# Third attention: biases for the maxima added by VectorE, biases turned in transpose mode, band products in column tiles

### Which function is being tuned?

```python
scores = jnp.einsum('bhqd,bhkd->bhqk', Q, K) / SCALE
idx = _rel_idx(s)                       # clip(k - q, -128, 128) + 128
rel_k = pek[idx]
scores = scores + jnp.einsum('bhqd,qkd->bhqk', Q, rel_k) / SCALE
causal = jnp.tril(jnp.ones((s, s), dtype=bool))
scores = jnp.where(causal[None, None], scores, -jnp.inf)
attn = jax.nn.softmax(scores, axis=-1)
out = jnp.einsum('bhqk,bhkd->bhqd', attn, V)
rel_v = pev[idx]
out = out + jnp.einsum('bhqk,qkd->bhqd', attn, rel_v)
out = out.transpose(0, 2, 1, 3).reshape(b, s, D)
return out @ Wo.T
```

### What was edited?

VectorE adds the biases of both heads to the scores in PSUM by one `tensor_tensor`, then takes both maxima; the keys' constant rows are set to minus one (`MINUS_ONES`), so the maxima need no negation. In `turned_scores` the biases come first, turned by a matmul with `is_transpose=True`, and the product of keys and queries is accumulated onto them. `s_ps` becomes a ring of four single banks. The band products are computed for a whole quad, in four column tiles of 32 by groups of four queries, into `o_ps` ahead of `attend`; one mask operation for a quad reads 512 elements instead of two of 1024.

```diff
-    BAND, ATTEND_AT = 5, 8
+    BAND_AT, ATTEND_AT = 9, 11
...
-        st_ps, s_ps, o_ps = s.ps("st_ps", [P, 3, S]), s.ps("s_ps", [P, 2, 2, S]), s.ps("o_ps", [P, S])
+        st_ps, s_ps, o_ps = s.ps("st_ps", [P, 3, S]), s.ps("s_ps", [P, 4, S]), s.ps("o_ps", [P, S])
...
                 for par in range(2):
-                    pe.matmul(out[:, par, 0:w], cols(QS, KR6, b % 2, par, g, j * P, P), cols(KS, KR6, b % 2, par, g, 0, w),
-                              start=True, stop=False, skip_group_check=True)
-                for par in range(2):
-                    last = pe.matmul(out[:, par, w - ww:w], ident[:], BIAS[:, k % SLOTS_R, TB * par + j, 2 * P - ww:2 * P],
-                                     start=False, stop=True, skip_group_check=True)
-                last.then_inc(scores_ready, 1)
+                    pe.matmul(out[par][:, 0:w], cols(QS, KR6, b % 2, par, g, j * P, P), cols(KS, KR6, b % 2, par, g, 0, w),
+                              start=True, stop=True, skip_group_check=True).then_inc(scores_ready, 1)
...
+                    pe.matmul(st_ps[:, e % 3, q0:q0 + P], BIAS[:, k % SLOTS_R, TB * par + kb, P:2 * P], ident[:],
+                              start=True, stop=False, is_transpose=True, skip_group_check=True)
+                    if kb + 1 < TB:
+                        pe.matmul(st_ps[:, e % 3, q0 + P:q0 + 2 * P], BIAS[:, k % SLOTS_R, TB * par + kb + 1, 0:P], ident[:],
+                                  start=False, stop=False, is_transpose=True, skip_group_check=True)
...
+            def band(T, half):
+                if half == 0:
+                    pe.wait_ge(probs_ready, 16 * (T + 1))
+                    if T >= 1:
+                        pe.wait_ge(o_copied, T)
                 row = list(PTS[:].ap[0])
-                for g in range(8):
+                for g in range(4 * half, 4 * half + 4):
                     for i in range(2):
...
+                        for c in range(4):
+                            first = probs(T, 0, 0, i * P + 16 * g + 4 * c, 4)
+                            moving = bass.AP(first.tensor, first.offset, [row, [(3 * TB + 1) * P, 4], [4 * P, TB - i], [1, 4]])
+                            o = o_ps[32 * c:32 * c + 32, 64 * g + 4 * i:64 * g + 4 * i + 4]
+                            to = bass.AP(o.tensor, o.offset, [list(o.ap[0]), [4 * TB, 4], [4, TB - i], [1, 4]])
+                            y = (252 if i == 0 else 124) - 16 * g - 4 * c
+                            last = pe.matmul(to, Z[:, y * HD:(y + 4) * HD], moving, start=(i == 0), stop=True, skip_group_check=True)
...
             def attend(T, kb):
                 if kb == 0:
-                    pe.wait_ge(probs_ready, 16 * (T + 1) - 2 * (TB - 1))
                     pe.wait_ge(vr_ready, T + 1)
-                    if T >= 1:
-                        pe.wait_ge(o_copied, T)
...
+                    pe.wait_ge(band_copied, T + 1)
...
-                    dve.wait_ge(scores_ready, a + 1)
-                    dve.tensor_reduce(NM[:, k % 2, j, :], s_ps[:, ring["s", a] % 2, :, 0:(j + 1) * P], AX.X, ALU.max, negate=True).then_inc(max_ready, 1)
+                    w, ww = (j + 1) * P, min((j + 1) * P, 2 * P)
+                    if j == 0:
+                        dve.wait_ge(bias_loaded[k % SLOTS_R], 16 * len(BIAS_WINDOWS) * (k // SLOTS_R + 1))
+                    dve.wait_ge(scores_ready, 2 * a + 2)
+                    at = ring["s", 2 * a] % 4
+                    both = s_ps[:, at:at + 2, w - ww:w]
+                    dve.tensor_tensor(both, both, BIAS[:, k % SLOTS_R].rearrange("p (h j) c -> p j h c", h=2)[:, j, :, 2 * P - ww:2 * P], ALU.add)
+                    dve.drain()
+                    dve.tensor_reduce(NM[:, k % 2, j, :], s_ps[:, at:at + 2, 0:w], AX.X, ALU.max).then_inc(max_ready, 2)
```

More of the change, by code:

```diff
@@ L105, in host_constants @@
     lane = np.arange(P)[:, None]
-    c["band_mask"] = (lane // HD == 15 - np.arange(16)[None, :]).astype(np.float32)
-    c["band_sum"] = (lane % HD == np.arange(32)[None, :]).astype(np.float32)
+    c["band_mask"] = (lane % 32 // HD == 3 - np.arange(4)[None, :]).astype(np.float32)
+    c["band_sum"] = ((lane // 32 == np.arange(P)[None, :] // 32) & (lane % HD == np.arange(P)[None, :] % 32)).astype(np.float32)
     c["tile_idx"] = np.broadcast_to(np.arange(TILES, dtype=np.float32), (P, TILES)).copy()
@@ L429, in _ @@
                 VR, BIAS, base, KS = blank
-                dve.memset(KS[:, 0, :].bitcast(F32), TWO_ONES).then_inc(blanked, 1)
-                dve.memset(KS[:, 1, :].bitcast(F32), TWO_ONES)
+                dve.memset(KS[:, 0, :].bitcast(F32), MINUS_ONES).then_inc(blanked, 1)
+                dve.memset(KS[:, 1, :].bitcast(F32), MINUS_ONES)
                 dve.memset(VR[:], 0.0)
@@ L498 @@
 STEPS = 8 * NQ
+MINUS_ONES = float(np.array([0xBF80BF80], np.uint32).view(np.float32)[0])
 TWO_ONES = float(np.array([0x3F803F80], np.uint32).view(np.float32)[0])
@@ L952, in relative_heads @@
         MT = s.sb("MT", [4, 2, S], BF16)
-        VB = spare[:, 0:4 * S].rearrange("p (h f) -> p h f", h=4)
+        VB = spare[:, 0:2 * S].rearrange("p (a f) -> p a f", a=2)
         RS = spare[:, 4 * S:8 * S].rearrange("p (a h c) -> p a h c", a=2, c=P)
-        st_ps, s_ps, o_ps = s.ps("st_ps", [P, 3, S]), s.ps("s_ps", [P, 2, 2, S]), s.ps("o_ps", [P, S])
+        st_ps, s_ps, o_ps = s.ps("st_ps", [P, 3, S]), s.ps("s_ps", [P, 4, S]), s.ps("o_ps", [P, S])
         loaded = [s.sem("loaded0"), s.sem("loaded1")]
@@ L981, in relative_heads @@
             k = pair_of(t, MAKE)
-            if k is not None:
[L983 to L991, removed]
+            for par in range(2):
+                if k is not None:
+                    ring["r", 2 * k + par] = n
+                    n += 1
+            for par in range(2):
+                if 0 <= t + LEAD_R < STEPS_R:
+                    ring["s", 2 * (t + LEAD_R) + par] = n
+                    n += 1
+            k = pair_of(t, MINUS)
+            if k is not None:
+                ring["m", k] = n
+                n += 2
         users = {r: key for key, r in ring.items()}
         def freed(kind, k):
-            return {"r": rel_copied, "s": max_ready, "m": mt_copied, "b": band_copied}[kind], k + 1
+            return {"r": rel_copied, "s": max_ready, "m": mt_copied}[kind], k + 1
         def cols(t, rows, buf, par, g, lo, n):
@@ L1024, in _ @@
                 if k is not None:
-                    sp.wait_ge(rel_copied, k + 1)
+                    sp.wait_ge(rel_copied, 2 * k + 2)
                     if k >= SLOTS_D:
@@ L1046, in _ @@
                     load(b + 2)
-                T = quad_of(t, ATTEND_AT + 5)
+                T = quad_of(t, ATTEND_AT + TB)
                 if T is not None:
@@ L1069, in slot @@
                 r = ring[kind, k]
-                if r >= 2:
-                    pe.wait_ge(*freed(*users[r - 2]))
-                return s_ps[:, r % 2, :, :]
+                if r >= 4:
+                    pe.wait_ge(*freed(*users.get(r - 4, users[(r - 4) // 2 * 2])))
+                return s_ps[:, r % 4, :]
             def relative(k):
@@ L1076, in relative @@
                 pe.wait_ge(loaded[b % 2], 16 * 4 * (b // 2 + 1))
-                out = slot("r", k)
+                out = [slot("r", 2 * k + par) for par in range(2)]
                 for j in range(TB):
                     for par in range(2):
-                        last = pe.matmul(out[:, par, j * P:(j + 1) * P], cols(QS, KR6, b % 2, par, g, j * P, P), rel_k[64 * par:64 * par + KR6, :],
+                        last = pe.matmul(out[par][:, j * P:(j + 1) * P], cols(QS, KR6, b % 2, par, g, j * P, P), rel_k[64 * par:64 * par + KR6, :],
                                          start=True, stop=True, skip_group_check=True)
-                last.then_inc(rel_ready, 1)
+                        if j == TB - 1:
+                            last.then_inc(rel_ready, 1)
             def scores(a):
@@ L1086, in scores @@
                 b, g = k // 8, k % 8
[L1087 to L1090, removed]
+                w = (j + 1) * P
+                out = [slot("s", 2 * a + par) for par in range(2)]
                 for par in range(2):
-                    pe.matmul(out[:, par, 0:w], cols(QS, KR6, b % 2, par, g, j * P, P), cols(KS, KR6, b % 2, par, g, 0, w),
-                              start=True, stop=False, skip_group_check=True)
-                for par in range(2):
-                    last = pe.matmul(out[:, par, w - ww:w], ident[:], BIAS[:, k % SLOTS_R, TB * par + j, 2 * P - ww:2 * P],
-                                     start=False, stop=True, skip_group_check=True)
-                last.then_inc(scores_ready, 1)
+                    pe.matmul(out[par][:, 0:w], cols(QS, KR6, b % 2, par, g, j * P, P), cols(KS, KR6, b % 2, par, g, 0, w),
+                              start=True, stop=True, skip_group_check=True).then_inc(scores_ready, 1)
             def turned_scores(t):
@@ L1102, in turned_scores @@
                 if kb == 0:
```

(66 more changed lines are left out.)

### Where does the old version spend its time?

How to read it: one execution, slowest core, us unless ns; L and a number is a source line. 1 busy time by engine, 2 the same in 40 slices (tenths; PEclk the granted TensorE clock), 3 DMA queues, 4 the chain that set the end, 5 groups by cost and what they waited for, 6 DMA issues and landing times. The chain is left out here.

```text
span 4032.4 us, 67844 instructions
## 1 busy us (share of the span) xinstructions
PE 3128.0 (78%) x25323; PEld 1920.2 (48%) x25387; DVE 2169.2 (54%) x3601; ACT 1610.4 (40%) x3913; POOL 862.0 (21%) x1125
## 2 busy tenths in 40 slices
PE   3888765876667787787874999999999841958886
PEld 2444343544434444444442677777777631922221
DVE  5776485549656666666634333333323251468885
ACT  2555523212245455555542333333333211337766
POOL 4000012222244444444422000000000015022220
PEclk8888887878789998998986999999999955979989
DMA  6223120001000000000007544434443135233331
GB/s 184 45 58 61 26 95 1 1 12 35 1 19 19 20 10 19 13 17 19 10 10 193 114 105 101 100 94 105 102 98 94 38 94 170 67 53 65 66 63 29
DMA packets 330531, 244.88 MB, mean 61 GB/s; under 512 B 56850, under 2 KB 305372, under 8 KB 330084
## 3 DMA queue, kind: packets, MB, share of 16 engines
q1 hardware_dynamic: 304836, 210.25, 23.1%
q0 software_dynamic: 9184, 21.03, 1.8%
q10 hardware_dynamic: 16192, 9.30, 0.8%
HBM read 125.66 MB, written 99.11 MB: 56 GB/s over the span
## 5 line engine op out<-in xcount | busy, mean ns | idle before, releaser
L858 DVE TENSOR_REDUCE a_soft_NM<-a_soft_s_ps 128x2 f32<-128x1024 f32 (+3 forms) x512 | 512.0, 1019 | 166.5 <-PE a_soft_s_ps L784 97.6
L904 ACT ACTIVATE a_soft_PTS<-a_soft_st_ps 128x512 f32<-128x512 f32 (+3 forms) x1024 | 458.0, 522 | 143.7 <-PE a_soft_st_ps L760 97.0
L1221 ACT ACTIVATE a_soft_PTS<-a_soft_st_ps 128x512 f32<-128x512 f32 (+3 forms) x512 | 210.7, 437 | 624.3 <-PE a_soft_st_ps L1116 601.7
L1186 DVE TENSOR_REDUCE a_soft_NM<-a_soft_s_ps 128x2 f32<-128x256 f32 (+3 forms) x256 | 211.1, 825 | 439.5 <-PE a_soft_s_ps L1095 439.5
L755 PE MATMUL a_soft_st_ps<-a_soft_QS,a_soft_KS 50*128 50x512 bf16 (+4 forms) x1024 | 257.7, 364 | 47.6 <-ACT a_soft_PTS L904 26.4
L1095 PE MATMUL a_soft_s_ps<-a_BIAS,net_ident 128*128 128x256 f32 (+1 forms) x1024 | 266.3, 383 | 0.0
L797 PE MATMUL a_soft_o_ps<-a_soft_PTS,a_soft_VR 128*32 128x512 f32 (+3 forms) x2048 | 247.2, 557 | 0.1
L2375 PE MATMUL f_run_ps<-f_WQKV,f_run_HT 128*128 128x512 f32 x384 | 229.1, 687 | 18.8 <-POOL f_run_HT L2499 10.6
L2506 POOL TENSOR_TENSOR f_run_QK<-f_run_QK,w_RAW 128x512 f32<-128x512 f32 x128 | 163.4, 1277 | 351.8 <-DVE w_RAW L2561 349.6
L1132 PE MATMUL a_soft_s_ps<-a_soft_PTS,a_Z 128*128 128x128 f32 (+1 forms) x2048 | 237.5, 274 | 0.0
L1132 PEld LDWEIGHTS a_soft_s_ps<-a_soft_PTS,a_Z 128*128 128x128 f32 x2048 | 233.8, 192 | 0.8 <-ACT a_soft_PTS L1221 0.8
(11 more groups left out here) (420 smaller groups left out, 6492.2 us busy)
## 6 DMA issues: line engine op xcount, KB each, us to landing
a_BIAS<-skew_d SPq DMA_DIRECT2D x128, 382.0 KB, 5.2
skew_d<-net_XNT SPq DMA_DIRECT2D x64, 512.0 KB, 4.7
query_rows_d<-a_proj_PARTS SPq DMA_DIRECT2D x96, 128.0 KB, 3.1
key_rows_d<-a_proj_PARTS SPq DMA_DIRECT2D x96, 128.0 KB, 3.7
a_soft_QS<-query_rows_d SPq DMA_DIRECT2D x32, 384.0 KB
f_run_V<-f_run_V SPq DMA_DIRECT2D x16, 512.0 KB, 4.5
heads_d<-a_soft_OS SPq DMA_DIRECT2D x384, 18.0 KB
query_rows_d<-a_proj_PARTS POOLq DMA_DIRECT2D x48, 128.0 KB, 3.3
```

Of the source, the lines that this page charges most:

```text
L858: dve.tensor_reduce(NM[:, T % 2, j, p, :], s_ps[:, ring["s", a] % 2, :, 0:width(j)], AX.X, ALU.max, negate=True).then_inc(max_ready, 1)
L904: act.activation(PTS[:, T % 2, 2 * p + par, kb, q0:S], st_ps[:, e % 3, q0:S], ACT.Exp, scale=scale).then_inc(probs_ready, 1)
L1186: dve.tensor_reduce(NM[:, k % 2, j, :], s_ps[:, ring["s", a] % 2, :, 0:(j + 1) * P], AX.X, ALU.max, negate=True).then_inc(max_ready, 1)
L1221: act.activation(probs(T, 2 * p + par, kb, kb * P, S - kb * P), st_ps[:, e % 3, kb * P:S], ACT.Exp).then_inc(probs_ready, 1)
```

### What were the times without the change?

| | before |
|---|---|
| median of three runs | 4037.34 us (4031.82 to 4039.14) |
| the profiled execution | 4034.2 us, span 4032.4 us |
| TensorE busy (matmul) | 3128.0 us, 78% |
| VectorE busy | 2169.2 us, 54% |
| ScalarE busy | 1610.4 us, 40% |
| mean granted clock | 0.881 |
| first and last start of the scores' bias matmul (line 1095) | 2211.6 and 3179.6 us |

### What did the forecast say?

TensorE, busy throughout the third attention, was taken to bound the kernel at 15.0 us a pair; relief less some 0.5 us of waits gave 5.3 us a pair, times 64, 340 us less: 3695 us, between 3600 and 3810 us.

### Faster or slower?

The edit saved 8.5% of the run time.

| | before | after |
|---|---|---|
| median | 4038.24 us (4031.82 to 4040.16, 4 runs) | 3692.99 us (3689.16 to 3701.70, 4 runs) |
| ratio | | 0.9151, interval 0.9131 to 0.9170 |
| span of the profiled execution | 4032.4 us | 3687.3 us |
| copies of the output out of PSUM, first to last start | 2275.6 to 3210.4 us | 2267.4 to 2866.4 us |
| a pair of heads (that distance / 62) | 15.08 us | 9.66 us |

The kernel is 345 us faster. There are 32 copies, one for each quad, so 31 intervals are 62 pairs. 64 pairs times 5.42 us are 347 us, and what follows the last copy takes 822.0 us before and 820.9 us after: the difference lies in this stage. Two of the kernels further down had one run of four in a slower state of the chip (4668.57 and 3746.19 us); their times are the medians of the other three.

What follows compares the result with a forecast made beforehand.

Steps and rivals of the forecast that it cites:

- The additions: Third attention, TensorE: adding the biases ahead of the maxima leaves its queue, 3.8 us less a pair of heads.
- Transpose mode: Turned biases on TensorE: 28 passes a pair, about 3.8 us, become 14 in transpose mode, saving 1 to 2 us.
- the 0.71 us row: Timeline row of the kernel before, whose pace priced the 28 passes of turned biases at about 3.8 us a pair.
- The band products: TensorE: 32 passes a pair, 3.7 us, become 128 half as wide, 2 to 4.3 us; perhaps 0.7 us saved.
- The waits: TensorE waiting on shared PSUM buffers, VectorE and the bias loads: may add some 0.5 us a pair.
- the transfers, at 7 us a pair: DMA engines: need 0.47 of 15 us, 7 us a pair, and get tight; no time was added for it.
- VectorE: Gains additions of about 0.7 us a step, less most mask work: 5 to about 6.7 us a pair, below TensorE.
- The sum: TensorE left with 9 to 9.5 us a pair plus 0.5 us waits: 5.3 us less, times 64, 340 us.

### Why was the prediction right, and where it was not?

The forecast was 3695 us and the kernel took 3692.99 us; the cause is the one that was forecast, but two terms of the sum were wrong and cancelled, so that the total came this close is luck. TensorE was to be left with 9 to 9.5 us of work a pair and 0.5 us of waits; it has 8.0 us of work and 1.67 us of waits.

The main cause: the stage was set by TensorE's queue, busy in all of its time, and the change takes 7.6 us of 15.08 us off that queue for each of 64 pairs: 3.73 us of bias additions, 1.42 us of the turned biases, 2.42 us of band products. A pair now takes 9.66 us. Made alone in the kernel before, the additions on VectorE brought 187 us (4037.92 to 3850.43 us), 2.98 us a pair of the 3.73 us; of the rest, 0.66 us became waits for banks of PSUM that VectorE frees later.

**The additions: right.** 3.8 us a pair were to leave TensorE; 3.73 us did.

**Transpose mode: right in work.** 1 to 2 us were expected from one pass in place of two; the trace shows one record for each, 0.11 us apart at full clock, and 1.42 us less a pair. In time, little of it is left: with the turned biases as plain matmuls again, and all else as changed, the kernel took 3705.55 us, only 12.6 us more, which is hardly clear of the noise. The 3.8 us of turned biases before the change were right (3.74), but not "at the pace of the 0.71 us row": four passes in 0.71 us would give 5.0 us for 28, and most of them go at 0.11 us.

**The band products: the step that failed.** The prediction counted 128 narrow passes a pair, at up to 0.034 us, and concluded that perhaps 0.7 us would be saved. There are 4096 records for 64 pairs, 64 a pair, half of that count; and at full clock they follow each other every 0.013 us, 0.8 us for 64. With the stretches at the lower clock the products hold TensorE 1.1 us a pair instead of 3.54, so the saving was 2.4 us, or 2.1 us if the standstills inside their runs (0.3 us a pair) are counted against them. With the band made as before and the rest as changed the kernel took 3836.83 us, 144 us more: the part that had been all but written off is the costliest one to undo. Some of that is not TensorE's work: the wide products then take two of the four shared PSUM banks again, and a wait of 0.97 us a pair for a bank that VectorE's maximum has to read came with them, against 0.07 us in the change.
The Trainium skill, TensorEngine Tiling (Array Packing), section Tiling Modes, says that the tiles work independently and load weights and multiply in parallel, and its overview gives up to four times for a side of 32. The trace agrees in kind: 3.54 us became 1.1 us a pair, or 1.4 us with the standstills, a factor of 2.5 to 3.2, at a mean clock of 0.90.

**The waits: the other term that was mis-sized.** About 0.5 us a pair were allowed for waits and nothing for the clock. TensorE is idle for 1.67 us a pair: 0.7 us for the rows of the maxima, which are transferred back to stand beside the queries, 0.4 us for a PSUM bank that ScalarE empties, 0.3 us in standstills inside the runs of band products, for which the profile shows no releaser, and the rest in small waits. Its remaining work, the same as before but for the sum of the band products, which is made in quarter-width pieces, takes 4.55 instead of 4.07 us at a mean clock of 0.90. The prediction did say that the transfers, at 7 us a pair, would get tight, but gave them no time: they take 0.77 of 9.66 us, 7.4 us, and since a pair's bias loads may start only when the store of its relative scores has landed, 7.9 us after its issue, the loop of the transfers comes close to the pair's whole time (9.3 us in the loop that was timed). With one of the two bias loads left out and the engines' work unchanged, the kernel took 3625.72 us: 67 us, 1.0 us a pair, were lost to that load. Issuing the small rows of the maxima ahead of the large store did not help (3699.36 us): they then stood behind the loads.
Of the transfer queue the Trainium skill, DMA: Bandwidth & Descriptors, section Queues, rings and completion order, says that each DMA engine takes up a ring's descriptors in their order. The trace agrees: the rows, 2 KB each, were issued from 2604.94 us on, behind a 512 KB store, and TensorE's wait for them ended at 2612.25 us, when the loads that wait for that store were just issued (2612.19 us).

**VectorE: right.** It was to have about 6.7 us of work a pair and not to be the limit; it has 257.84 of 400 us, 6.2 of 9.66 us. An addition on 512 elements takes 0.70 us, as its price was taken from the maximum's row.

The sum: 3.73 + 1.42 + 2.42 us less work, 0.48 us more for slower work (4.55 less 4.07) and 1.67 us of waits make 5.42 us a pair, against 5.3 us forecast. What the band gave beyond the forecast, the waits and the clock took. With one part undone at a time, the kernel took 62 us more (additions), 13 us more (turned biases) and 144 us more (band), 219 us together and not 345: near the end TensorE's relief meets the transfers, and much of the work that is put back there goes into time that was idle or at the lower clock.

Open: whether volume or the queue's order makes the transfers' share of the limit, how much of the band's 144 us is TensorE's, what the standstills inside the band products wait for, and what would be left if the transfers were issued from two queues; no run separates these.

### What carries over to other kernels?

When an engine is busy for the whole of a stage, take work off it, but price every other loop of the stage at the new pace, the transfers' round trip first: here the queue of the transfers showed no wait for its own store at 15 us a pair, and stood 4.3 of 9.7 us for it after the change. The worth of a part depends on what else has been done, 187 us as the first and 62 us as the last here, so undoing parts and making them alone are two different questions. Count passes from the loop bounds before pricing them; a sum that comes out right may hold two errors.

### What did the runs show of the hardware?

After TensorE had waited 1.64 us for a transfer, it ran 5.35 us without a gap at a granted clock of 0.50, and turns started 0.21 us apart instead of 0.11. So such a wait is paid twice: the changed kernel's stage ran at a mean clock of 0.90, the one with half of the bias loads at 0.97, and the one with TensorE's additions back, which is idle for 0.50 us a pair, at 1.00.

Narrow f32 passes (64 or 48 columns, 56 on average, in four column tiles of 32) start every 0.013 us at full clock. Four times that, 0.053 us, is a tile's time for 56 columns, about the pace for a column of the wide passes (0.11 us for 112 on average): within a run nothing was lost to the smaller instructions. Between them something was: in the changed kernel TensorE stood still 13 times in this stage, for 21.7 us in all, mostly inside these runs, each time until 1.3 to 1.8 us after a 16 KB transfer of instructions had ended; with wide products, before the change or put back after it, not once. That it was out of instructions fits this; it was not tested.
